# A fifteenth table picked by one-hot matmuls, the last two tables picked by batch halves among the products of a DLRM tower

## The diff under test

Table 18 (1,250 rows) joins the picked tables at the end; eleven tables are gathered. Picks 0 to 12 stay whole. The last two (13: 1,000 rows, 14: 1,250 rows) are picked in two halves of 256 items: first halves of both, then the second half of 13, whose low part and the second half of 14 stand between the products of tiles 0 and 1. Those tiles need only the first halves. Pick 14 has no partner, and its masks are built 512 wide. Two transpose groups ((2, 0) and (2, 2)) move one pick earlier, and the third group has three transposes in place of four.

```diff
@@ -17,17 +17,22 @@
 CHUNK_ROWS = FIRSTS_PER_CHUNK * BANDS
 BIAS_ROW = CHUNK_ROWS
 SMALL = [1, 2, 4, 5, 11, 13, 14, 16, 22, 23, 24, 25]
-BIG = [7, 12]
-BIG_COUPLES = [2]
-PICKED = SMALL[:4] + BIG + SMALL[4:]
+BIG = [7, 12, 18]
+BIG_PICKS = [4, 5, 14]
+PICKED = SMALL[:4] + BIG[:2] + SMALL[4:] + BIG[2:]
 PICKS = len(PICKED)
-COUPLES = PICKS // 2
+WHOLE = PICKS - 2
+PARTS = [(i, 0, 2) for i in range(WHOLE)] + [(WHOLE, 0, 1), (WHOLE + 1, 0, 1), (WHOLE, 1, 2), (WHOLE + 1, 1, 2)]
+SIDE = 256
+COUPLES = -(-PICKS // 2)
 GATHERED = [f for f in range(TABLES) if f not in PICKED]
 ORDER = PICKED + GATHERED
 SMALL_ROWS, BIG_ROWS = 1000, 1250
 RPP, BIG_RPP = -(-SMALL_ROWS // 128), -(-BIG_ROWS // 128)
 RAWS = 3
 WARM_UP = 14
+NARROW = (0, 1, 14)
+ACT_SHARE = {}
 HALF = RPP // 2
 FIRST_G = 1 + PICKS
 
@@ -36,7 +41,12 @@
 
 
 def rpp(i):
-    return BIG_RPP if i // 2 in BIG_COUPLES else RPP
+    return BIG_RPP if i in BIG_PICKS else RPP
+
+
+def leads(i):
+
+    return i in NARROW or i % 2 == 0
 
 
 def places(i):
@@ -45,17 +55,30 @@
     return list(range(half, rpp(i))) + list(range(1, half)) + [0]
 
 
-def dve_onehots(j):
-
-    return sum((2 if k == 0 else 1) * (rpp(2 * k) - 1) for k in range(j))
-
-
-def act_onehots(j):
-    return sum(2 if k == 0 else 1 for k in range(j))
-
-
-AFTER_PICK = {2: [(0, 0)], 3: [(0, 1)], 4: [(0, 2)], 6: [(1, 0)], 7: [(1, 1)], 8: [(1, 2)], 10: [(2, 0)], 11: [(2, 1)],
-              13: [(2, 2)]}
+def act_chunks(i):
+    return places(i)[rpp(i) - ACT_SHARE.get(i, 1):]
+
+
+def dve_chunks(i):
+    return places(i)[:rpp(i) - ACT_SHARE.get(i, 1)]
+
+
+def dve_onehots(i):
+
+    return sum(len(dve_chunks(k)) for k in range(i) if leads(k))
+
+
+def act_onehots(i):
+
+    return sum(len(act_chunks(k)) for k in range(i) if leads(k))
+
+
+def leader(i):
+    return i if leads(i) else i - 1
+
+
+AFTER_PICK = {2: [(0, 0)], 3: [(0, 1)], 4: [(0, 2)], 6: [(1, 0)], 7: [(1, 1)], 8: [(1, 2)], 9: [(2, 0)], 11: [(2, 1)],
+              12: [(2, 2)]}
 TAIL_TURNS = [(3, 0), ("z", 0), (3, 1), ("z", 1), (3, 2), ("z", 2), ("z", 3)]
 TURN_ORDER = [rows for i in range(PICKS) for rows in AFTER_PICK.get(i, [])] + TAIL_TURNS
 PLACE = {what: n for n, what in enumerate(TURN_ORDER)}
@@ -115,11 +138,25 @@
         def first_row(i):
             return RPP if rpp(i) > RPP else 0
 
-        def onehot_of(i, c):
-
+        def compared(i, c):
+
+
+
+
+            if i in NARROW:
+                return onehot[i // 2 % 2][:, c % RPP, i % 2 + c // RPP, :]
             if c < RPP:
                 return onehot[i // 2 % 2][:, c, :, :]
             return onehot_far[:, c - RPP, :, :]
+
+        def onehot_of(i, c):
+            return compared(i, c) if i in NARROW else compared(i, c)[:, i % 2, :]
+
+        def ids_of(i):
+            return ids_wide[i // 2 % 2][:, i % 2, :] if i in NARROW else ids_wide[i // 2 % 2][:]
+
+        def distance_of(i):
+            return distance[:, i % 2, :] if i in NARROW else distance[:]
 
         ids_in = sem("ids_in")
         first_wide_in = sem("first_wide_in")
@@ -165,24 +202,29 @@
 
         @block.sync
         def _(sp):
+            def wide_ids(j):
+                tables_of = min(2, PICKS - 2 * j)
+                sp.dma_start(ids_wide[j % 2][:, 0:tables_of, :], picked_ids[2 * j:2 * j + tables_of].partition_broadcast(128)
+                             ).then_inc(wide_in[j % 2], 16)
+
             sp.dma_start(ids_all[:], ids).then_inc(ids_in, 16)
             sp.dma_start(table_raw[0][:, HALF:RPP, :], picked[0][:, HALF:RPP, :]).then_inc(first_half_in, 16)
             sp.dma_start(table_raw[0][:, 0:HALF, :], picked[0][:, 0:HALF, :]).then_inc(table_in[0], 16)
-            sp.dma_start(ids_wide[0][:, 1, :], picked_ids[0][1].partition_broadcast(128)).then_inc(wide_in[0], 16)
+            sp.dma_start(ids_wide[0][:, 1, :], picked_ids[1].partition_broadcast(128)).then_inc(wide_in[0], 16)
             for i in range(1, PICKS):
                 if i % 2 == 1 and i + 1 < PICKS:
                     j = (i + 1) // 2
                     if j >= 2:
-                        sp.wait_ge(onehot_ready, dve_onehots(j - 1))
-                        sp.wait_ge(distance_ready, act_onehots(j - 1))
-                    sp.dma_start(ids_wide[j % 2][:], picked_ids[j].partition_broadcast(128)).then_inc(wide_in[j % 2], 16)
+                        sp.wait_ge(onehot_ready, dve_onehots(2 * j - 2))
+                        sp.wait_ge(distance_ready, act_onehots(2 * j - 2))
+                    wide_ids(j)
                 if i >= RAWS:
                     sp.wait_ge(lo_ready, i - RAWS + 1)
                     sp.wait_ge(hi_ready, i - RAWS + 1)
                 sp.dma_start(table_raw[i % RAWS][:, 0:rpp(i), :], picked[i]).then_inc(table_in[i % RAWS], 16)
                 if i == 2:
                     sp.dma_start(bottom_t[:], bottom_turned).then_inc(bottom_in, 16)
-            sp.wait_ge(picked_done, 2 * BIG_COUPLES[-1] + 2)
+            sp.wait_ge(picked_done, BIG_PICKS[1] + 1)
             for c in range(CHUNKS + 1):
                 sp.dma_start(w1_sb[:, c, :], w1[128 * c:128 * c + 128, :]).then_inc(w1_in, 16)
             sp.dma_start(w2_sb[:], w2.rearrange("(c p) n -> p c n", p=128)).then_inc(mlp_in, 16)
@@ -237,17 +279,13 @@
                 j = i // 2
                 if i == 0:
                     dve.wait_ge(first_wide_in, 16)
-                elif i == 1 or i % 2 == 0:
+                elif leads(i):
                     dve.wait_ge(wide_in[j % 2], 16 * (j // 2 + 1))
                 if i % 2 == 0 and j >= 2:
                     dve.wait_ge(picked_done, 2 * (j - 1))
-                for c in places(i)[:-1]:
-                    row = row_of[:, first_row(i) + c:first_row(i) + c + 1]
-                    if j == 0:
-                        nc.vector.tensor_scalar(onehot[0][:, c, i, :], ids_wide[0][:, i, :], row,
-                                                None, ALU.is_equal).then_inc(onehot_ready, 1)
-                    elif i % 2 == 0:
-                        nc.vector.tensor_scalar(onehot_of(i, c), ids_wide[j % 2][:], row,
+                if leads(i):
+                    for c in dve_chunks(i):
+                        nc.vector.tensor_scalar(compared(i, c), ids_of(i), row_of[:, first_row(i) + c:first_row(i) + c + 1],
                                                 None, ALU.is_equal).then_inc(onehot_ready, 1)
                 if i == 0:
                     dve.wait_ge(first_half_in, 16)
...
@@ -368,24 +412,33 @@
                 act.wait_ge(y_done, t + 1)
                 nc.scalar.copy(y_sb[:, bass.ts(t, TILE)], mlp_ps[0][0:1, 3, :]).then_inc(y_ready, 1)
 
-            act.dma_start(ids_wide[0][:, 0, :], picked_ids[0][0].partition_broadcast(128)).then_inc(first_wide_in, 16)
+            act.dma_start(ids_wide[0][:, 0, :], picked_ids[0].partition_broadcast(128)).then_inc(first_wide_in, 16)
             act.wait_ge(row_int_ready, 2)
             nc.scalar.activation(minus_row[:], row_int[:], ACT.Copy, scale=-1.0).then_inc(minus_row_ready, 1)
             act.wait_ge(minus_row_ready, 1)
-            for i in range(PICKS + 2):
-                if i < PICKS:
-                    table_high(i)
+            for i in range(WHOLE + 1):
+                operands(i)
                 if i == 3:
                     act.wait_ge(bottom_in, 16)
                     nc.scalar.copy(features[:, :, 0, :], bottom_t[:].rearrange("p (b i) -> p b i", i=2)).then_inc(bottom_ready, 1)
                 for rows_of in AFTER_PICK.get(i - 2, []):
                     turn_out(PLACE[rows_of])
-                if 1 <= i <= PICKS:
+                if 1 <= i < WHOLE:
                     pick_out(i - 1)
+            ids_distance(PICKS - 1, 0)
+            near_onehots(PICKS - 1, 0)
+            table_high(PICKS - 1)
+            pick_out(WHOLE - 1)
+            for rows_of in AFTER_PICK.get(WHOLE - 1, []):
+                turn_out(PLACE[rows_of])
+            pick_out(WHOLE)
+            pick_out(WHOLE + 1)
+            pick_out(WHOLE + 2)
             act.wait_ge(fills_ready, 4)
             act.wait_ge(mlp_in, 48)
-            act.wait_ge(onehot_act, act_onehots(COUPLES))
+            act.wait_ge(onehot_act, act_onehots(PICKS))
             bands_out(0)
+            pick_out(WHOLE + 3)
             bands_out(1)
             h1_out(0, 0)
             h1_out(0, 1)
@@ -412,34 +465,38 @@
 
         @block.tensor
         def _(pe):
-            def pick(i):
-
+            def acc(i, begin, end):
+                return pick_ps[i % 2][:, 2 * begin:2 * end, :].rearrange("p a b -> p (a b)")
+
+            def pick_high(part):
+                i, begin, end = PARTS[part]
                 if i == 0:
                     pe.wait_ge(first_hi_ready, 1)
-                else:
+                elif begin == 0:
                     pe.wait_ge(hi_ready, i + 1)
-                if i >= 2:
-                    pe.wait_ge(picks_ready, i - 1)
-                acc = pick_ps[i % 2][:].rearrange("p a b -> p (a b)")
+                if part >= 2:
```

(75 more changed lines are left out.)

## The program it belongs to

```python
e = jnp.stack([tbl_0[ids[:, 0]], ..., tbl_25[ids[:, 25]]], axis=1)   # 512 x 26 x 128
all_emb = jnp.concatenate([bottom_output[:, None, :], e], axis=1)     # 27 features
gram = jnp.einsum('bfd,bgd->bfg', all_emb, all_emb)
z = gram[:, _TRIU_I, _TRIU_J]                                         # 351 products, k=1
h = jnp.concatenate([z, r_bottom_output], axis=1)
h = jnp.maximum(h @ W_top1 + b_top1, 0.0)     # 479 -> 512
h = jnp.maximum(h @ W_top2 + b_top2, 0.0)     # 512 -> 256
y = h @ W_top3                                # 256 -> 1
```

## The kernel as it stood

| | |
|---|---|
| time, median of 3 | 118.13 us (117.13 to 118.19) |
| profiled execution, its own time | 118.85 us |
| its span | 116.8 us |
| TensorE busy | 104.8 us, 90% of the span |
| VectorE, ScalarE busy | 64.9 us, 55.4 us |
| GpSimd busy | 56.3 us |
| TensorE's share of the chain that ended last | 75% |
| granted TensorE clock | 1.00 in every stretch read |

### One profiled run, no edit

The page is one execution under the profiler, slowest core; times in us unless marked ns, Lnnn a source line. Parts: engine busy times, 40 slices in busy tenths (PEclk is TensorE's granted clock), DMA queues, the critical chain, the costliest instruction groups (busy, mean ns, idle before and its releaser), DMA issues.

```text
span 116.8 us, 3505 instructions
## 1 busy us (share of the span) xinstructions
PE 104.8 (90%) x1552; PEld 88.4 (76%) x1552; DVE 64.9 (56%) x94; ACT 55.4 (47%) x85; POOL 56.3 (48%) x56
## 2 busy tenths in 40 slices
PE   6997988999999999999999985457949999999993
PEld 6985854888888888888888864347948999797990
DVE  5699999997994997987973000714301521231000
ACT  5184955696585595793992030300412241243132
POOL 2078777777878778777788677600000000000000
DMA  3998389798857857948981122210000000000000
GB/s 49 295 389 331 124 347 322 191 365 226 272 213 216 272 185 208 321 152 251 340 265 45 45 58 60 51 28 6 0 6 6 6 0 6 6 6 0 0 0 1
DMA packets 6544, 16.53 MB, mean 142 GB/s; under 512 B 1665, under 2 KB 2177, under 8 KB 6530
## 3 DMA queue, kind: packets, MB, share of 16 engines
q1 hardware_dynamic: 4850, 12.90, 32.2%
q0 software_dynamic: 1536, 3.15, 10.1%
q10 hardware_dynamic: 144, 0.26, 1.1%
HBM read 16.31 MB, written 0.00 MB: 140 GB/s over the span
## 4 chain that ended last, share of the span: by engine, by line
PE 75%; DVE 8%; DMA 7%; issue 7%; ACT 2%; SPq 0%; DVEq 0%
PE mlp_ps L441 20%; PE mlp_ps L432 18%; PE mlp_ps L488 13%; PE prod_ps L470 10%; PE mlp_ps L508 6%; PE turn_ps L457 5%; DVE onehot L247 4%; DMA ids_wide<-in_picked_ids_dram 4%; DMA table_raw<-in_picked_small_dram 3%; DVE table_lo L232 2%; PE turn_ps L482 2%; ACT h L364 1%; PE mlp_ps L515 1%; DVE onehot L250 1%; SPq L178 0%
## 5 line engine op out<-in xcount | busy, mean ns | idle before, releaser
L215 POOL DMA_INDIRECT rows<-in_tbl_dram,ids_all x48 | 55.5, 1156 | 18.4 <-issue 14.3
L432 PE MATMUL mlp_ps<-onehot,table_hi 128*128 128x512 f32 x112 | 30.1, 404 | 1.1 <-ACT table_hi L326 0.6
L441 PE MATMUL mlp_ps<-onehot,table_lo 128*128 128x512 f32 x112 | 28.5, 393 | 0.4 <-DVE table_lo L232 0.4
L250 DVE TENSOR_SCALAR onehot<-ids_wide,row_of 128x1024 fp32r<-128x1024 int32 x42 | 28.5, 745 | 0.0
L441 PEld LDWEIGHTS mlp_ps<-onehot,table_lo 128*128 128x128 f32 x112 | 20.9, 188 | 5.6 <-DVE table_lo L232 1.1
L432 PEld LDWEIGHTS mlp_ps<-onehot,table_hi 128*128 128x128 f32 x112 | 20.2, 188 | 6.4 <-DVE onehot L250 1.7
L232 DVE TENSOR_TENSOR table_lo<-table_raw,table_hi 128x1024 fp32r<-128x1024 f32 (+2 forms) x15 | 17.5, 1180 | 5.0 <-ACT table_hi L326 4.3
L470 PE MATMUL prod_ps<-features 128*27 128x27 f32 x1024 | 12.4, 195 | 6.9 <-issue 6.6
L470 PEld LDWEIGHTS prod_ps<-features 128*27 128x27 f32 x1024 | 10.8, 108 | 8.6 <-issue 8.1
L326 ACT CAST table_hi<-table_raw 128x1024 fp32r<-128x1024 f32 (+2 forms) x14 | 14.7, 1051 | 4.6 <-DMA table_raw<-in_picked_small_dram 3.7
L340 ACT COPY features<-mlp_ps 128x512 f32<-128x512 f32 x14 | 9.2, 658 | 15.5 <-PE mlp_ps L441 15.4
(11 more groups left out here) (38 smaller groups left out, 68.9 us busy)
## 6 DMA issues: line engine op xcount, KB each, us to landing
table_raw<-in_picked_small_dram SPq DMA_DIRECT2D x11, 512.0 KB, 5.3
ids_wide<-in_picked_ids_dram SPq DMA_DIRECT2D x6, 512.0 KB, 4.4
table_raw<-in_picked_big_dram SPq DMA_DIRECT2D x2, 640.0 KB, 7.3
w_sb<-in_W_top_dram SPq DMA_DIRECT2D x4, 256.0 KB, 4.8
rows<-in_tbl_dram,ids_all POOLq DMA_INDIRECT x48, 4.3
table_raw<-in_picked_small_dram SPq DMA_DIRECT2D x2, 256.0 KB, 4.8
w_sb<-in_W_top_dram SPq DMA_DIRECT2D x1, 512.0 KB
ids_wide<-in_picked_ids_dram ACTq DMA_DIRECT2D x1, 256.0 KB, 4.5
```

The lines of the kernel that those rows point to most:

```text
L215: nc.gpsimd.indirect_dma_start(out=rows[t % 2][:, slot - FIRST_G, :], out_offset=None, in_=tables[table], in_offset=bass.IndirectOffsetOnA ...
L250: nc.vector.tensor_scalar(onehot_of(i, c), ids_wide[j % 2][:], row, None, ALU.is_equal).then_inc(onehot_ready, 1)
L432: nc.tensor.matmul(acc, table_hi[i % 2][:, c, :], onehot_of(i, c)[:, i % 2, :], start=(n == 0), stop=False)
L441: last = nc.tensor.matmul(acc, table_lo[i % 2][:, c, :], onehot_of(i, c)[:, i % 2, :], start=False, stop=(n == rpp(i) - 1))
```

## Timing with the edit

Change in run time: +3.2%.

| | before | after |
|---|---|---|
| time, median of 10 | 118.45 us | 121.84 us (121.23 to 123.67) |
| ratio, 95% interval | | 1.032 (1.026 to 1.038) |
| span of the profiled execution | 116.8 us | 120.3 us |
| TensorE busy | 104.8 us | 109.1 us |
| TensorE idle put down to "issue" | 6.6 us | 5.5 us |

The change makes the kernel 3.2% slower. Ratios and their intervals come from undisturbed executions alone, so they can differ from the quotient of two medians.

What follows compares the result with a forecast made beforehand. TensorE's stream was taken to set the end: products about 1.1 us later, their stretch +0.5 to +1.5 us, part of the late 1.53 us gap regained, about +0.9 us in sum. Forecast 119.0 us, range 116.7 to 120.9.

Steps and rivals of the forecast that it cites:

- A fifteenth table adds 4.6 us of TensorE work: TensorE, net: 40 half matmuls 4.8 us, halving table 14 adds 0.2 us, four transposes fewer take off 0.44 us.
- Products begin about 1.1 us later: Ahead of the first product: 44 halves replace a whole pick, so the products start about 1.1 us later.
- The forecast's own terms (5.3 - 3.6 - 0.3 - 0.4): Ahead of the first product: 44 halves 5.3 us, replaced pick 3.6, three transposes 0.3, wait now covered 0.4.
- VectorE's extra masks and the last low half should just arrive in time: VectorE ahead of the products: its extra masks and last low half, some 5 us behind 62 us, just make it.
- The stretch of products grows by 0.5 to 1.5 us: Products behind the last pick: between gaps filled (1.3 us shorter) and added instructions (+0.8 us), taken as +0.5 to +1.5 us.
- 28 more matmuls as a fifth of a block: Instruction supply in the products: blocks came every 3.9 us, so 28 halves were put at +0.8 us.
- Part of the late gap of 1.53 us comes back: TensorE's late idle gap of 1.53 us: part of it is won back; the prediction states no size.
- The sum of 0.9 us: Whole kernel: later products, longer stretch and part of the late gap regained net about +0.9 us, giving 119.0 us.
- The other side, 116.1 us with all gaps filled: Strongest opposing case: 4.6 us of work fills all 6.6 us of gaps, giving 116.1 us; faster by over 1%: 0.22.

## Review

### Why the prediction was wrong

The time went beyond the forecast range: 121.84 us measured, 119.0 us (116.7 to 120.9) forecast.

**The main cause.** TensorE's instructions come in blocks of 256, that is 128 records of a weight load and a matmul, each fetched while the one before it runs. In the stretch of products a block that had to be waited for began 3.3 to 4.2 us after the one before, and a block nearly all of products is used up in about 2 us. The change put 25 more records ahead of the products, so the first border among them moved from the 42nd record to the 17th, and four blocks in place of three had to arrive ahead of layer 1 of tile 0. That stretch grew from 13.2 to 16.1 us, and the idle time in it was 4.9 us in place of 4.7, for all the new matmuls put there. The proof is a change of the warm-up alone: with the same work and 88 more records at the start, layer 1 of tile 0 began 4.1 us earlier and the span fell from 120.3 to 116.8 us, and with 128 more, one whole block, it came back to 120.2 us (medians 119.5 and 122.1 us).

**"A fifteenth table adds 4.6 us of TensorE work": right.** TensorE's busy time grew by 4.3 us, 104.8 to 109.1 us. The halves of 256 columns came 0.12 us apart (eight in 0.96 us), as assumed.

**"Products begin about 1.1 us later": too small.** They began 1.7 us later, at 69.55 us. The forecast's own terms (5.3 - 3.6 - 0.3 - 0.4) give 1.0. It said that VectorE's extra masks and the last low half should just arrive in time; the low half of the last pick came 0.4 us late, and the rest was small change ahead of it.

**"The stretch of products grows by 0.5 to 1.5 us": this is the step that failed.** It grew by 2.9 us. I had read the blocks rightly, but then spread them as a rate: 28 more matmuls as a fifth of a block, 0.8 us. Blocks come whole. What to count with was there: the trace of before has its first gap behind 170 records, so its border lies at record 42; 25 more records ahead put it at 17, and a fourth border then falls ahead of layer 1 of tile 0, which has 551 records ahead of it in place of 523. With the borders where they had been, the fourth would have fallen just behind those 551. Nor is work among the products free wherever it stands. The block of one half, four transposes and 122 products was worth 2.0 us and left a gap of 2.20 us, while the other three blocks held eight, nine and ten halves. With all halves ahead of the products the kernel took 122.0 us, the same as with them in between.

**"Part of the late gap of 1.53 us comes back": right in size, by luck.** The sum of 0.9 us takes 1.2 us for it. The gap went whole, because its border moved and not because new work filled it, and that gave back 1.9 us up to layer 1 of tile 1, but a new gap and small changes took 0.8 us behind it, which leaves 1.1 us. 1.7 + 2.9 - 1.9 + 0.8 is the 3.5 us between the spans.

**The other side, 116.1 us with all gaps filled, was possible in part.** With the borders moved by 88 records the halves fall one lot into each block, the idle time in which TensorE waited for nothing that the profile shows is 2.5 us in place of 5.5 us, and the profiled execution has the span of the kernel before, 116.8 us, though TensorE does about 4 us more work. Its four executions took 118.4 to 120.2 us, beside 118.2 us for the kernel before. The kernel before with the same 88 records more at its start had a span of 116.3 us. So the table costs little there and wins nothing. The halves alone, without the table, brought no gain that is shown: 116.9 to 119.0 us, beside 117.6 to 118.9.

**What stays open.** Block starts that had to be waited for lie sometimes 3.3 and sometimes 4.2 us apart, once 4.6 us. The traces show where the difference lies: the packet starts 0.7 to 2.0 us after the block before has begun and takes 0.9 to 1.5 us, and the next block begins 1.2 to 1.6 us after its end. Why a packet starts late was not settled. In the kernel before, moving the borders by 36 records cost about 6 us, and part of that was a granted clock of 0.50 near 20 us and from 74 to 86 us; in the stretch of products the two were not separated. All halves ahead of the products with well-placed borders was not tried.

### What to carry to other kernels

Where hundreds of very short matmuls follow each other, reckon TensorE's instructions as a supply of whole blocks: find the gaps, count the records between them, and work out on which instruction each border falls after the change, before summing any work. Longer matmuls among the short ones pay only if each block gets its share. A few cheap matmuls in an idle place at the start move all the borders, which makes a good test of such a theory, with a whole block as its control.

### What the runs showed of the hardware

- TensorE's weight loads, matmuls and separate semaphore waits are fetched in blocks of 256. In eight kernels all 38 gaps of this kind leave a remainder of 192 to 194 when TensorE's instructions ahead of them are counted from its first and divided by 256. The first of them stood 170, 145, 185, 145, 245, 162, 134 and 210 records behind the first product; four of these places (185, the second 145, 134, 210) were reckoned ahead of the run.
- The next block began 3.3 to 4.2 us after the last one had begun. Its packet of 16 KB takes 0.9 to 1.5 us of that, and 1.2 to 1.6 us pass between the packet's end and the block's first weight load. With next to no other traffic (4 GB/s) it was no faster. In the kernel before with 88 records more at the start it even took 4.6 us once, from 91.77 to 96.39 us; there the packet started 2.0 us after 91.77 us.
- An edit of the warm-up alone moved the time of the kernel before by 5% (124.02 us against 118.08 us), part of it by the clock.
- In that run the granted clock stood at 0.50 from 74 to 86 us behind gaps of 0.4 and 1.88 us in the stretch of products, and was back at 1.00 at 88 us, behind a layer that had kept TensorE busy. A gap alone does not tell: with all halves ahead of the products it fell to 0.50 behind a gap of 2.29 us, while behind the gap of 2.20 us in the changed kernel it stayed at 1.00.
